# First expert layer of an early-fusion model: gate logits computed with the gate weights stationary

## What was changed

In `ffn0` the gate logits are made the other way round: `f0_Wg` (128 x 8 per chunk) is stationary and the 328 columns of a group's `hid` are moving, so that the logits come out with the experts on 8 partitions and the tokens along the row, in bank 6 or 7. ACT takes them out into a new tile `glT` and adds the bias there, per partition. Four transposes per group put them where they were before. Two semaphores are added. The bias becomes a column of 8 partitions, one word wide, so that all that lies behind it in `p_rest` moves down by 7 words.

```diff
-    "rest": [("f0_Wg", 128, (2, 8)), ("f0_bg", 1, (8,)), ("f0_Wd", 128, (2, 8, D)), ("f1_gateT", 128, (2, 16)),
+    "rest": [("f0_Wg", 128, (2, 8)), ("f0_bg", 8, (1,)), ("f0_Wd", 128, (2, 8, D)), ("f1_gateT", 128, (2, 16)),
...
+        glT = sb("glT", [8, GROUPS, COLS])
+        glT_ps, glT_ready = sem("glT_ps", "glT_ready")
...
             for g in range(GROUPS):
                 pe.wait_ge(hid_ready, 2 * g + 2)
+                for c in (1, 0):
+                    last = pe.matmul(ps[6 + g][0:8, 0:COLS], w.f0_Wg[:, c, :], hid[:, g, c, :], start=(c == 1), stop=(c == 0))
+                last.then_inc(glT_ps, 1)
+            for g in range(GROUPS):
+                pe.wait_ge(glT_ready, g + 1)
                 for u in range(U):
-                    o = ps[g][0:TP, u * 8:(u + 1) * 8]
-                    for c in range(2):
-                        pe.matmul(o, hid[:, g, c, u * TP:(u + 1) * TP], w.f0_Wg[:, c, :], start=(c == 0), stop=False)
-                    last = pe.matmul(o, w.ones_row[:, 0:TP], w.f0_bg[:, :], start=False, stop=True)
+                    last = pe.transpose(ps[g][0:TP, u * 8:(u + 1) * 8], glT[:, g, u * TP:(u + 1) * TP], w.ident[0:8, 0:8])
                 last.then_inc(logit_ps, 1)
...
+            for g in range(GROUPS):
+                act.wait_ge(glT_ps, g + 1)
+                act.activation(glT[:, g, :], ps[6 + g][0:8, 0:COLS], ACT.Identity, bias=w.f0_bg[:, 0:1]
+                               ).then_inc(glT_ready, 1)
             for g in range(GROUPS):
                 act.wait_ge(z_ready, g + 1)
                 act.activation(tiles(ex, g), tiles(z, g), ACT.Exp).then_inc(ex_ready, 1)
...
-    v["f0_Wg"], v["f0_bg"] = chunks(x["L0_ffn_Wg"]), x["L0_ffn_bg"].reshape(1, 8)
+    v["f0_Wg"], v["f0_bg"] = chunks(x["L0_ffn_Wg"]), x["L0_ffn_bg"].reshape(8, 1)
```

## The program it belongs to

```python
def _L0_ffn_ref(x, W1, b1, Wg, bg, Wd, bd):
    xf = x.reshape(-1, orig_shape[-1])
    H = jax.nn.gelu(xf @ W1 + b1, approximate=False)
    probs = jax.nn.softmax((H @ Wg + bg) / TEMP, axis=-1)
    assign = jnp.argmax(probs, axis=-1)
    out = jnp.zeros_like(xf)
    for e in range(Wd.shape[0]):
        y = H @ Wd[e] + bd[e]
        sel = (assign == e)[:, None]
        out = out + jnp.where(sel, probs[:, e:e + 1] * y, 0.0)
    return out.reshape(orig_shape)
```

## Where the time went without the edit

| | |
|---|---|
| three runs | 1359.35, 1360.59, 1365.64 us; median 1360.59 us |
| profiled execution, its own time | 1360.61 us |
| its span, first to last instruction | 1358.7 us |
| mean granted clock of PE over the span | 0.741 of full speed |
| busy: PE / DVE / ACT / POOL | 894.4 / 854.7 / 499.8 / 166.0 us |
| share of the span: PE / DVE / ACT / POOL | 66% / 63% / 37% / 12% |

### One profiled run, no edit

How to read it: one execution, slowest core, us unless ns; L and a number is a source line. 1 busy time by engine, 2 the same in 40 slices (tenths; PEclk the granted TensorE clock), 3 DMA queues, 4 the chain that set the end, 5 groups by cost and what they waited for, 6 DMA issues and landing times. The chain is left out here.

```text
span 1358.7 us, 18577 instructions
## 1 busy us (share of the span) xinstructions
PE 894.4 (66%) x6838; PEld 592.0 (44%) x6840; DVE 854.7 (63%) x1896; ACT 499.8 (37%) x1064; POOL 166.0 (12%) x198
## 2 busy tenths in 40 slices
PE   3775786793667766465657767867648576755547
PEld 1233355572255344364433443745435452444435
DVE  6874545726643769977478635646455456798775
ACT  1642131151412248754335312121414131786532
POOL 0441001020420000000106200010114100000010
PEclk7895896985786888555779658978859768965558
DMA  6000000000000000000000000000000000000000
GB/s 209 1 1 0 1 1 1 1 2 1 0 1 1 1 1 0 1 0 1 1 6 0 1 1 0 1 1 2 2 1 0 1 0 1 0 1 1 1 0 6
DMA packets 3004, 8.59 MB, mean 6 GB/s; under 512 B 1593, under 2 KB 1593, under 8 KB 2721
## 3 DMA queue, kind: packets, MB, share of 16 engines
q1 hardware_dynamic: 2914, 7.41, 1.8%
HBM read 7.08 MB, written 0.34 MB: 5 GB/s over the span
## 5 line engine op out<-in xcount | busy, mean ns | idle before, releaser
L457 PE MATMUL banks<-p_embed,xn 82*64 82x82 f32 x112 | 21.1, 344 | 126.6 <-DVE xn L425 126.6
L2406 PE MATMUL banks<-attn_diag,attn_e 82*82 82x82 f32 x512 | 66.8, 309 | 41.1 <-DVE attn_z L2648 22.3
L2406 PEld LDWEIGHTS banks<-attn_diag,attn_e 82*82 82x82 f32 x512 | 61.3, 220 | 54.2 <-issue 31.8
L2420 PE MATMUL banks<-attn_frac,attn_vals 82*64 82x82 f32 x512 | 42.5, 349 | 59.0 <-DVE attn_frac L2683 59.0
L437 POOL TENSOR_TENSOR ffn_sums<-ffn_sums,neg_half 82x4 f32<-82x4 f32 x28 | 27.7, 1005 | 425.9 <-DVE ffn_sums L422 425.9
L1651 ACT ACTIVATE ffn_probs<-banks 82x984 f32<-82x984 f32 x40 | 37.3, 982 | 100.9 <-PE banks L1540 100.9
L457 PEld LDWEIGHTS banks<-p_embed,xn 82*64 82x64 f32 x112 | 12.7, 159 | 133.5 <-DVE xn L425 133.5
L537 POOL TENSOR_TENSOR mamba_drive<-mamba_spread_b,mamba_dtx 128x328 f32<-128x328 f32 x64 | 57.2, 901 | 70.4 <-DVE mamba_dtx L761 36.2
L2420 PEld LDWEIGHTS banks<-attn_frac,attn_vals 82*64 82x64 f32 x512 | 35.9, 225 | 66.4 <-DVE attn_frac L2683 33.2
L825 DVE TENSOR_TENSOR_SCAN mamba_state<-banks,mamba_drive 128x328 f32<-128x328 f32 x64 | 53.4, 834 | 14.3 <-issue 7.2
L1583 DVE TENSOR_REDUCE ffn_maxima<-banks 82x4 f32<-82x328 f32 x80 | 47.9, 660 | 13.7 <-PE banks L1551 13.7
(11 more groups left out here) (433 smaller groups left out, 2417.1 us busy)
## 6 DMA issues: line engine op xcount, KB each, us to landing
p_rest<-p_rest_dram SPq DMA_DIRECT2D x1, 2474.0 KB
low<-p_low_rest_dram SPq DMA_DIRECT2D x1, 1524.5 KB
patches<-p_patches_dram SPq DMA_DIRECT2D x3, 288.0 KB, 3.8
p_pairs<-p_pairs_dram SPq DMA_DIRECT2D x1, 514.0 KB
p_scan<-p_scan_dram SPq DMA_DIRECT2D x1, 419.5 KB
p_narrow_rest<-p_narrow_rest_dram SPq DMA_DIRECT2D x1, 381.0 KB
h<-p_text_dram SPq DMA_DIRECT2D x2, 164.0 KB
out_dram<-h SPq DMA_DIRECT2D x4, 82.0 KB
```

Of the source, the lines that this page charges most:

```text
L457: last = pe.transpose(w.psum[bank][0:f, u * TP:(u + 1) * TP], src[:, u, :], w.ident[0:TP, 0:TP])
L2406: last = pe.matmul(ps[4 + par][0:TP, (2 * c + t) * TP:(2 * c + t + 1) * TP], e[:, i, par, c, t * TP:(t + 1) * TP], diag[:, j % 2, 2 * par ...
L2420: last = pe.matmul(ps[6 + tile % 2][par * D:(par + 1) * D, 0:TP], vals[:, 2 * (tile // 2) + t, hd * D:(hd + 1) * D], frac[:, j % STEPS, pa ...
```

## Forecast, written ahead of the run

PE was taken to bound `ffn0`, whose end starts the next layer. Logits 5.67 us plus first tile 3.70 us gave 9.4 us off 1360.6, so 1351.2 us, with a range of 1348.0 to 1355.5 us.

## On the chip

The edit saved 1.1% of the run time.

The changed kernel takes 1346.85 us, the median of 4 runs (1344.79 to 1349.17), beside 1363.12 us for the kernel before in the same comparison (1359.35 to 1366.25, 4 runs): ratio 0.9886, 95% interval 0.9866 to 0.9906. The profiled execution took 1349.17 us; its page begins with a span of 1347.5 us, where the one before had 1358.7.

What follows compares the result with a forecast made beforehand.

Steps and rivals of the forecast that it cites:

- What bounds the layer: `ffn0`: PE sets the layer's end; gates are early, tiles late, and VectorE waits 2.31 us for the first expert tile.
- Term 1: Gate logits on PE in `ffn0`: 2.71 us less in pass 0 and 2.96 in pass 1, sum 5.67 us.
- the twin in `ffn1`: Gate logits of `ffn1`, already made the new way with the same counts per pass: 3.24 us at full clock.
- the 0.6 given as the sign: In `ffn0`, the four transposes were to stand behind a wait for ScalarE of under 0.6 us.
- Term 2: First expert tile of `ffn0`: clock stays at 2.4 GHz, saving 1.97 us in pass 0 and 1.73 in pass 1, together 3.70.
- What was costed at nothing: `ffn0`: evacuations, table load, later gates (2.1 us after the logits), semaphores and parameter shift were to add no time.
- Rivals A and B: `ffn0`: A, clock falls all the same, 1354.9 us, chance 0.12; B, expert weights stream slower, 1365.8 us, chance 0.03.
- Rival C: Layers behind `ffn0`: clock answers the shift, 2.6 us a step; chance 0.10 of a net loss leaving under 6.8 us gain.

Runs made afterwards that it cites:

- a_narrow: The changed kernel with 32 narrow logit matmuls per pass, whose results nothing reads, ahead of the expert tiles; 1367.23 us, a single execution.
- b_busy: The kernel before with three more 512-column matmuls after each tile's logits, whose results nothing reads; 1358.41 us, a single execution.
- experiments 5 and 6: Unread VectorE operations added at the end of `ffn0`: two to the changed kernel, 1354.16 us; two reductions to the kernel before, 1355.85 us.
- a_delay2: The changed kernel with two VectorE operations at the end of `ffn0` whose results nothing reads, run once more for a comparable profile; 1352.6 us.
- a_tile: The changed kernel with the first expert tile issued ahead of the transposes; 1340.47 us, 0.9837 of the kernel before.
- a_pad: The changed kernel with 7 unused words behind the gate bias, so later parameters lie where they lay before; 1347.92 us.

## Looking back

### Why the prediction was wrong, and where it was right

**What bounds the layer: right.** PE set the end of `ffn0`, and VectorE's first product is still released by PE.

**Term 1: right.** 3.24 us was read from the twin in `ffn1` and 3.25 was measured, twice. PE's wait for the second evacuation is 0.36 us, under the 0.6 given as the sign. The same instructions in another layer were the best price list.

**Term 2: right.** The first tile was to fall from 4.20 and 3.96 us to 2.23 and fell to 2.22. Its reason, that the narrow matmuls lose the clock without a gap in PE's row, was confirmed by `a_narrow` and `b_busy`. The rule that the Trainium skill gives on the page "TensorE: Matmul & The Clock Gate", section "Why this matters for your kernels", which ties the fall to idle gaps of PE, does not cover it as the rows stand: in `a_narrow` PE's row is busy for 6.44 of the 6.44 us from 136.66 to 143.10, in which the clock fell.

**What was costed at nothing: right.** Best read at 142.55, gates at 144.62, so 2.07 us where 2.1 was written; they were ready 0.22 us before the first product.

**Rivals A and B: out.** Clock 1.00 in the first tile; tiles 2.21 us with the weights at word 17.

**Rival C: the step that failed.** It saw that the earlier trace rows hold two lengths of one layer, and then took them for noise of either sign: 2.6 us a step, a chance of 0.10 and that only for a loss, nothing in the predicted number. Two things were wrong in that. First, it isn't noise of the layer: the length follows from when `ffn0` ends (experiments 5 and 6, and the table). Second, the size: 2.77 + 2.54 = 5.3 us in the profiled pair and about 6.7 on the average of two profiles, not one step of 2.6. The profile before had a second long stretch, `ffn1` of pass 0 (166.30 against 163.43 us), that the prediction didn't look at, though the start of `ffn2` is the next row of this kind in the timeline. The sum of 9.4 us for the layer itself stood at 9.6; what was missing is the sum behind it, and the range stopped at one step in favour. With the two that came, 1351.2 - 5.3 = 1345.9 us, beside the 1346.85 measured.

The size could have been read ahead, the sign not. In the profile before one `attn1` and one `ffn1` of the two passes were long, so a shift had as much to lose as to win, and 1.2 us more in `ffn0` is enough to lose it in `attn1` (`a_delay2`). That the change moved both to their short length was luck.

**What stays open.** Which place in `ffn0` the clock keeps step with (its end, or the rise of the clock inside it) wasn't separated. Why the three long `ffn1` are all in pass 0 isn't known: a shift of 0.24 us separates them from the rest, and `ffn1`'s share of the gain, 2.77 us, was not moved by a delay of its own. That the clock in `ffn2` is what `a_tile` gains more is read from its profile and that of `b_busy` and was not tried by a delay either; the timed gain of `a_tile` over the changed kernel, 5 to 6 us, is larger than the 1.5 + 2.6 us that the profile shows. And the stretch ahead of `ffn0` in pass 0 differs from one execution to the next in every kernel (`ffn0` starts at 123.54 to 129.29 us), so that one profile's span says less than the layer lengths in it.

### What to carry to other kernels

Price a moved path by its twin elsewhere in the same trace, at the clock that the twin had, and give TensorE wide columns ahead of dense work: a stretch of narrow matmuls lost the clock here though it left no gap in PE's row. Before forecasting a shift of a whole program, compare every unchanged layer between passes: two lengths of one layer, with the granted clock rising at two places in it, mean that a shift can move it from one to the other; the count of long ones is what it can win, that of short ones what it can lose, and both belong in the range. A change worth under one per cent should be judged by layer lengths as well as by the total, since 1.2 us more per pass in `ffn0` cost 7 to 9 us in the changed kernel, and 1.2 to 1.7 us more per pass in the kernel before gained 6.

### What was not expected of the hardware

- Work that nothing needs made the kernel faster: `b_delay` adds two reductions per pass and takes 0.9942 of the time (0.992 to 0.9963).
- A layer of 55 us answers to some tenths of a microsecond: `attn1` took 57.25 us behind an `ffn0` of 39.25 and 54.75 behind one of 39.53.
- The granted clock fell to 0.50 while PE's row had no idle time, during 8-column matmuls, in the kernel before and again in `a_narrow`, and didn't fall where 512-column matmuls stood between them.
- An f32 moving operand that begins at an odd word streams as fast as one that doesn't: 2.21 us a tile at word 17, and 2.21 in `a_pad` at word 24.
